# Issuing the channel-permuting SBUF-to-SBUF DMAs from GpSimd instead of SyncE in a two-layer grouped-convolution kernel

## What was changed

GpSimd gets the move of both layers, with the same two waits and the same four DMAs each, and increments the same semaphores. It walks the 128 units in steps written out, without a hardware loop; layer 0's move of a step comes ahead of layer 1's. SyncE keeps loads and stores. Before, GpSimd issued nothing after its memsets at the start.

```diff
--- before.py
+++ after.py
@@ -207,15 +207,6 @@
                       .then_inc(w1_loaded, 16)
             load(0, 0, 1)
 
-            def move(n, y, slot, filled):
-                sp.wait_ge(taps_done[n], LATER_TAPS * (y + 1))
-                if filled is not None:
-
-                    sp.wait_ge(*filled)
-                for r in range(P // QUAD):
-                    src = acc_sb[n][r::P // QUAD, slot, :, :].rearrange("p r w -> p (r w)")
-                    sp.dma_start(q_sb[n][QUAD * r:QUAD * (r + 1), slot, :], src).then_inc(q_moved[n][slot], 16)
-
             def step(s, u, i):
                 for part in range(2):
                     if active(s, -1):
@@ -223,10 +214,6 @@
 
                             sp.wait_ge(mid_filled, 4 * (s - LAG_MID) + 2 * part + 2)
                         load(s + 1, (u + 1) % UNITS, part)
-                    n, lag, filled = ((0, LAG_DW0, mid_filled), (1, LAG_DW1, o_filled))[part]
-                    if active(s, lag):
-                        y = s - lag
-                        move(n, y, (u - lag) % 2, (filled, 4 * (y - 1)) if active(s, lag + 2) else None)
                     if active(s, LAG_OUT):
                         store(s - LAG_OUT, (u - LAG_OUT) % 2, part)
 
@@ -242,6 +229,23 @@
             nc.gpsimd.memset(ones_rows[:, :].bitcast(F32), 1.0).then_inc(blocks, 1)
             for n in range(LAYERS):
                 nc.gpsimd.memset(h_sb[n][:, :, :], 0.0).then_inc(borders, 1)
+
+            def move(n, y, filled):
+
+                slot = y % 2
+                pool.wait_ge(taps_done[n], LATER_TAPS * (y + 1))
+                if y >= 2:
+
+                    pool.wait_ge(filled, 4 * (y - 1))
+                for r in range(P // QUAD):
+                    src = acc_sb[n][r::P // QUAD, slot, :, :].rearrange("p r w -> p (r w)")
+                    nc.gpsimd.dma_start(q_sb[n][QUAD * r:QUAD * (r + 1), slot, :], src).then_inc(q_moved[n][slot], 16)
+
+            for s in range(LAG_DW0, TOTAL + LAG_DW1):
+                if active(s, LAG_DW0):
+                    move(0, s - LAG_DW0, mid_filled)
+                if active(s, LAG_DW1):
+                    move(1, s - LAG_DW1, o_filled)
 
         @block.tensor
         def _(pe):
```

## The computation

```python
def layer(x, w1, b1, dw_w, dw_b, w2, b2, bn1..bn4):      # G = 8 groups, 128 hidden channels
    h = group_conv1x1(x, w1, b1)                         # 512 -> 128
    h = relu(bn1(h))
    h = channel_shuffle(h, G)
    h = bn2(depthwise3x3(h, dw_w, dw_b))
    h = bn3(h)
    h = bn4(group_conv1x1(h, w2, b2))                    # 128 -> 512
    return relu(x + h)
```

## Baseline

| | before |
|---|---|
| median of 3 runs | 2095.66 us (2093.3 to 2097.47) |
| the profiled execution | 2091.27 us, span 2089.5 us |
| busy in the span: PE, PEld, DVE, ACT, POOL | 1983.5 (95%), 1445.6 (69%), 1974.8 (95%), 1704.2 (82%), 6.9 us (0%) |
| chain that ended last | PE 70%, issue 9%, ACT 7%, DVE 5%, DMA 5%, SPq 2% |
| DMA queue q1 (all of SyncE's transfers) | 259712 packets, 514.22 MB, 88.5% of 16 engines |
| moves q_sb<-acc_sb | 1024 issues of 98.0 KB, 4.5 us from issue to landing |
| mean granted TensorE clock | 0.986 of full speed |

### Profiler output for the unedited kernel

How to read it: one execution, slowest core, us unless ns; L and a number is a source line. 1 busy time by engine, 2 the same in 40 slices (tenths; PEclk the granted TensorE clock), 3 DMA queues, 4 the chain that set the end, 5 groups by cost and what they waited for, 6 DMA issues and landing times.

```text
span 2089.5 us, 73809 instructions
## 1 busy us (share of the span) xinstructions
PE 1983.5 (95%) x29730; PEld 1445.6 (69%) x29730; DVE 1974.8 (95%) x2135; ACT 1704.2 (82%) x2307; POOL 6.9 (0%) x9
## 2 busy tenths in 40 slices
PE   3899999999999999999999999999999999999985
PEld 2567777777777777777777777767777767777764
DVE  4999999999999999999999999999999999999983
ACT  1788888888888888888888888888888888888863
POOL 1000000000000000000000000000000000000000
PEclk7999999999999999999999999999999999999997
DMA  5689999999999999999999999999999999999954
GB/s 116 158 246 261 257 262 262 261 256 260 263 260 260 259 259 261 259 261 257 261 263 259 257 261 259 262 256 259 261 262 256 260 260 258 262 259 260 259 161 147
DMA packets 259954, 518.12 MB, mean 248 GB/s; under 512 B 25984, under 2 KB 26240, under 8 KB 259712
## 3 DMA queue, kind: packets, MB, share of 16 engines
q1 hardware_dynamic: 259712, 514.22, 88.5%
HBM read 205.84 MB, written 205.52 MB: 197 GB/s over the span
## 4 chain that ended last, share of the span: by engine, by line
PE 70%; issue 9%; ACT 7%; DVE 5%; DMA 5%; SPq 2%; ACTq 0%; DVEq 0%
PE ps L319 15%; PE ps L297 14%; PE ps L351 10%; PE ps L311 9%; PE ps L341 9%; ACT out_sb L449 7%; PE ps L287 6%; DMA q_sb<-acc_sb 5%; PE ps L334 4%; DVE acc_sb L611 4%; PE ps L315 2%; SPq L217 2%; ACT h_sb L418 0%; DMA x_sb<-x 0%; ACT mid_sb L438 0%
## 5 line engine op out<-in xcount | busy, mean ns | idle before, releaser
L611 DVE SCALAR_TENSOR_TENSOR acc_sb<-h_sb,taps_sb,acc_sb 128x784 f32<-128x784 f32 x2048 | 1949.9, 1028 | 66.8 <-ACT h_sb L418 59.8
L449 ACT ACTIVATE out_sb<-ps 112x1024 f32<-112x1024 f32 (+1 forms) x512 | 441.9, 915 | 219.7 <-PE ps L351 219.7
L438 ACT ACTIVATE mid_sb<-ps 128x896 f32<-128x896 f32 (+1 forms) x512 | 394.8, 822 | 91.8 <-PE ps L319 91.8
L319 PEld LDWEIGHTS ps<-ident_sb,x_sb 112*128 112x128 f32 x3584 | 347.8, 142 | 103.8 <-issue 103.8
L287 PE MATMUL ps<-ident_sb,x_sb 112*128 112x112 f32 x3584 | 395.5, 262 | 11.2 <-DMA x_sb<-x 9.0
L319 PE MATMUL ps<-ident_sb,x_sb 112*128 112x112 f32 x3584 | 401.8, 264 | 0.0
L408 ACT COPY xt_sb<-ps 128x896 f32<-128x896 f32 (+1 forms) x512 | 392.8, 828 | 10.8 <-PE ps L287 10.5
L287 PEld LDWEIGHTS ps<-ident_sb,x_sb 112*128 112x128 f32 x3584 | 353.2, 142 | 23.5 <-issue 13.4
L418 ACT ACTIVATE h_sb<-ps,shift_c 128x448 f32<-128x448 f32 (+1 forms) x512 | 274.8, 593 | 35.2 <-PE ps L297 34.2
L311 PE MATMUL ps<-q_sb,w_sb 32*128 32x448 f32 (+1 forms) x2048 | 240.9, 538 | 42.6 <-ACT out_sb L449 21.0
L351 PE MATMUL ps<-ident_sb,mid_sb 64*112 64x64 f32 x7168 | 278.3, 225 | 0.0
(11 more groups left out here) (61 smaller groups left out, 166.3 us busy)
## 6 DMA issues: line engine op xcount, KB each, us to landing
x_sb<-x SPq DMA_DIRECT2D x128, 896.0 KB, 6.5
out<-out_sb SPq DMA_DIRECT2D x128, 896.0 KB, 4.9
q_sb<-acc_sb SPq DMA_DIRECT2D x1024, 98.0 KB, 4.5
x_sb<-x SPq DMA_DIRECT2D x128, 672.0 KB, 6.8
out<-out_sb SPq DMA_DIRECT2D x128, 672.0 KB, 5.0
out_sb<-w SPq DMA_DIRECT2D x1, 128.0 KB, 5.8
ident_sb<-ident SPq DMA_DIRECT2D x1, 64.0 KB, 1.9
out_sb<-w SPq DMA_DIRECT2D x4, 16.0 KB, 4.5
```

What stands on the lines that cost most here:

```text
L319: tr = pe.matmul(ps[:, c, TILE * t:TILE * (t + 1)], x_sb[:, uw, first + t, P * c:P * (c + 1)], ident_sb[0:TILE, 0:TILE], start=False, stop ...
L438: nc.scalar.activation(mid_sb[:, uw, 2 * pair:2 * pair + 2, a:b], ps[:, 2 * pair:2 * pair + 2, 0:b - a], ACT.Relu).then_inc(mid_ready, 1)
L449: nc.scalar.activation(dst.rearrange("p t (r c) -> p r t c", c=P), src, ACT.Relu).then_inc(o_ready, 1)
L611: nc.vector.scalar_tensor_tensor(out=total, in0=window, scalar=taps_sb[:, n, k:k + 1], in1=total, op0=ALU.mult, op1=ALU.add).then_inc(taps ...
```

## A guess before measuring

The prediction took TensorE as the bound, VectorE close behind; GpSimd's earlier start against slower issues and landings left a sum of zero within a few us, hence 2098 us, between 2084 and 2180.

## On the chip

The edit saved 0.5% of the run time.

The changed kernel takes 2085.23 us, the median of five runs (2081.88 to 2088.89); the kernel before takes 2095.66 us in five runs beside it (2092.74 to 2098.37). The ratio is 0.995, with a 95% interval of 0.9937 to 0.9963: faster by half a per cent, about 10 us. The profiled execution of the changed kernel took 2088.89 us, the slowest of its five, and that of the kernel before 2091.27 us, faster than any of its timed runs. So the two traces differ by only 2.4 us in their spans, and the traces show where time went, while the medians show how much.

What follows compares the result with a forecast made beforehand.

Steps and rivals of the forecast that it cites:

- a sum of zero: Whole kernel: gains and losses from moving the issues to GpSimd were to cancel within a few us.
- TensorE is the bound and little can be won: Between 150 and 1950 us: PE busy 1766.92 of 1800 us, so the waits in question are worth at most 0.2 to 1%.
- may go or double: Steady part, 150 to 1950 us: TensorE's 4.0 us of idling for the permuted sums could vanish or become twice as long.
- GpSimd takes about 1 us an issue, and its transfers land about 1 us later: Layer 1's move: GpSimd starts 1.5 us earlier, but slower issues and landing put the fourth near 1022.1, ahead of use at 1022.96.
- the move lands 1.5 us before its use, so the order matters little: Layer 1's move on SyncE: the fourth issue lands near 1021.5 for a use at 1022.96, a slack of 1.5 us.
- The strongest way to slower, GpSimd held up by VectorE: GpSimd's descriptor writing: about 2 us an issue, landing 2 us after use, 128 us in all, 2225 us; slower had 0.42.

## Looking back

### Why the prediction was wrong

It forecast 2098 us from a sum of zero, and gave slower a chance of 0.42, no change 0.36 and faster 0.22. The kernel became faster by 0.5%, 2085.23 against 2095.66 us: the time lay in the range, the direction was missed. Two steps failed: the cost put on GpSimd's issues and landings, which turned a gain of the steady part into nothing, and the drain, which was left out.

**The main cause.** Layer 1's moves had been waiting in SyncE's program order, behind loads and stores that wait for other engines; on GpSimd they wait for nothing but their own data and buffer. With GpSimd issuing every move but made to wait for what SyncE had waited for at each place, the kernel took 2096.69 us, ratio 0.9996 to the kernel before: all of the gain gone. With SyncE issuing everything and only layer 1's moves taken ahead of the load or store, it took 2081.68 us, ratio 0.9923: all of the gain there, without GpSimd. Layer 1's moves alone on GpSimd gave 0.9938, layer 0's alone 1.0006. So neither the second queue nor GpSimd's own issue speed made the difference. Nor did SyncE's issue time, which was longer with the new order (3.40 us for the four moves looked at) than before (2.48). The Trainium skill, "DMA: Bandwidth & Descriptors", section "Issuing engines are not separate DMA queues", says that transfers from different issuing engines run on the same 16 DMA engines and that issuing from several saves only sequencer time. The runs agree that the queue brings nothing; what was saved here, though, is the time that a ready transfer stood behind another one's wait, and reordering one sequencer saved it too.

**The step "TensorE is the bound and little can be won".** Right: busy 1766.92 of 1800 us before and 1770.42 after. The prediction itself put the waits at 0.2 to 1%, and 0.5% lies in that. In the sum they then stood only as 4.0 us that "may go or double".

**The step "GpSimd takes about 1 us an issue, and its transfers land about 1 us later".** This is the term of the sum that failed. The issues took 0.537 us each, 2.14 us for four, less than SyncE's 2.48, and landed 4.3 us after issue in the stretch looked at, where SyncE's had landed after 4.9. Over whole runs the landing went with the order and not with the engine: 4.4 us on GpSimd and 4.5 on SyncE in the old order, 4.0 and 3.9 in the new. The prediction had the fourth transfer land 0.9 us ahead of its use, after 1.5 us before; by these rows it lands at 1015.72 + 1.61 + 4.3 = 1021.6, 3.7 us ahead of its use at 1025.35. The margin grew where the sum had it shrink. The estimate of 1 us an issue rested on no row. Put right, the term makes the 4.0 us of waits go: the matmuls' waits fell to 1.5 us, and to 0.9 us with layer 1's moves alone on GpSimd.

**The step "the move lands 1.5 us before its use, so the order matters little".** It took one unit for all of them. In the trace before, TensorE's matmuls waited for a move in 8 places of the steady part, 4.0 us in all, so in some units that slack had run out. The weight loads' 23.2 us were hidden, as the prediction said: they were still 19.7 us with layer 1's moves alone on GpSimd, which has the whole gain. In the 111 units from 7 to 118 the four traced kernels with the old order took 1729.3 to 1731.8 us, the four with the new one 1725.0 to 1726.1: 4.6 us between the means.

**What was left out: the drain.** The sum looked only at the steady part. In the last units VectorE, ScalarE and TensorE wait for each other in turn and nothing hides a late move. Before the change TensorE waited twice there for a move, 4.44 and 4.46 us, the second time because the move stood behind a store that waited for ScalarE. After it, the second wait was 1.37 us, for ScalarE, and the last unit followed the one before it 2.0 us sooner (10.76 against 12.78 us). With the old order put back in the last seven steps alone the kernel took 2091.83 us, with it put back in all the others 2092.02 us, against 2085.23 us with it nowhere. Each part is thus worth about 6.7 us by medians, or 5.4 and 4.0 us by the ratios to the kernel before (0.9976 and 0.9969, against 0.995), of some 10 us in all, each known to 3 or 4 us. The traces show 4.6 us in the steady part and 2.0 us at the last unit; where the rest lies stays open.

**The strongest way to slower, GpSimd held up by VectorE.** It did not happen. Over 1024 issues the shortest took 536 ns, the median 536 and the longest 652, while VectorE was busy 1760.53 of 1800 us, and VectorE's instruction went from 1028 to 1031 ns. The Trainium skill, "SBUF — State Buffer", section "Who interferes with whom", says that a VectorE instruction with two SBUF inputs contends with a GpSimd instruction that reads SBUF, "not with one that only writes it". The trace agrees in so far as descriptor generation beside such VectorE instructions was not slowed.

### What to carry to other kernels

When one sequencer issues transfers for several stages, list what each waits for: a transfer whose data are ready stands behind every wait ahead of it. Read the price from the matmuls' own waits for the DMA (4.0 us here, 4.6 us won in the steady part) and not from the weight loads' (23.2 us before, 19.7 us in a kernel with the whole gain). Try another order on the same sequencer first; here it brought at least as much (0.9923) as a second issuing engine (0.995). And look at the fill and the drain by themselves: about half of this gain was in the last seven steps of 134, where what the steady part hides is exposed.

### What the runs showed of the hardware that was not expected

GpSimd's issue of a 98 KB SBUF-to-SBUF transfer took 536 to 652 ns, never more. SyncE's of the same transfer took 467 to 2020 ns in the kernel before, and the long ones came soon after another transfer of SyncE. Between 150 and 1950 us four moves took 2.4 us where 1.9 us or more had passed since the start of the load ahead of them, and up to 3.65 us (at 1902.64) right behind a load. In the drain the four of the last move, behind a store, took 4.35 us on SyncE, and 2.14 us on GpSimd (0.54 + 1.60). With SyncE's new order, about 1 us after a store, they took up to 5.15 us (at 1895.22), and the kernel was the fastest of all, so this had no visible price; what sets it is not shown. The moves' packets also fell: queue q1 lost 49152 packets (259712 - 210560) and GpSimd's queue has 32768 for the same bytes, so 48 per move became 32. With the old order on GpSimd the time was that of the kernel before (0.9996), so it brought nothing that these runs can show.
